# An expert-choice router that picks in two halves of the sequences, in one block with the experts

## What was changed

The router becomes a class whose parts are called from the expert block, so that there is one block and no barrier between them. Its buffers of half 0 and half 1 are separate. PE makes the logits of half 0 ahead of the rest of half 1; DVE picks half 0 alone, with each step waiting for the one before it, and the softmax steps of half 1 between its rounds. POOL starts the gathers of part 0 of expert 0 on the slots of half 0. DVE picks half 1 after that, with the two low-half splits of expert 0's part 0 between its rounds, and PE turns half 1's picks after the first gate and value of expert 0. The turning of part 1's rows moves later in expert 0. The store of `h` to the output comes after the stores of the normalised rows. The router takes the expert block's PSUM banks, and a buffer `gap` that nothing reads stands among those that stay.

```diff
--- before
+++ after
...
+class Router:
...
+    def __init__(self, sp, room, c, h, stats, xn_d, out, slot_i, slot_w, weights, r1_d, r2_d, banks):
+        sp.sb("gap", [P, 424])
+        self.p_r1, self.p_logit, self.p_rows, self.p_slot = banks[2:5], banks[5], banks[6], banks[7]
+        self.norm = Norm(sp, c, h, stats.mv, None, None, False, banks[0:2] + banks[6:8], whole=True, room=room)
+        self.x_hi, self.x_lo = room.sb("x_hi", [P, K, T], F32R), room.sb("x_lo", [P, K, T], F32R)
...
+    def sync(self, sync):
+        norm, weights = self.norm, self.weights
+        sync.dma_start(self.r1[:], self.r1_d).then_inc(self.small_in, 16)
+        sync.dma_start(self.r2[:], self.r2_d).then_inc(self.small_in, 16)
+        weights.load12(sync, weights.w12_d[0])
+        weights.load3(sync, weights.w3_d[0])
+        for i in range(CH):
+            sync.wait_ge(norm.xn_ok, 4 * i + 4)
+            sync.dma_start(self.xn_d[4 * i:4 * i + 4].rearrange("s b f -> b s f"), norm.xn[:, 4 * i:4 * i + 4, :])\
+                .then_inc(self.xn_stored, 16)
+        sync.dma_start(self.out.rearrange("s b f -> b s f"), self.h[:]).then_inc(self.h_stored, 16)
+
+    def tensor(self, pe):
...
+        def logits(i):
+            pe.wait_ge(self.act1_ok, i + 1)
+            for s in range(4 * i, 4 * i + 4):
+                mm = pe.matmul(self.p_logit[:, s * E1:(s + 1) * E1], self.act1[:, s * P:(s + 1) * P], self.r2[:],
+                               start=True, stop=True)
+            if i % 2:
+                mm.then_inc(self.logits_made, 1)
+
+        def turn_rows(i):
+            pe.wait_ge(self.logits_ok, i + 1)
+            if i == 0:
+                pe.wait_ge(self.norm.lo_ok, S)
+            pe.transpose(self.p_rows[:, i * P:(i + 1) * P], self.logit[i][:], self.c["ident"][:])\
+                .then_inc(self.rows_made, 1)
+
...
+        self.norm.tensor(pe, beside)
+        logits(1)
+        hidden(2, 2)
+        turn_rows(0)
+        for q in range(3):
+            hidden(3, q)
+        for i in range(2, CH):
+            logits(i)
+        turn_rows(1)
+        self.turn_slots(pe, 0)
+
+    def turn_slots(self, pe, i):
+        pe.wait_ge(self.twice_ok, 2 * i + 2)
+        for a in range(2):
+            n = 2 * i + a
+            mm = pe.transpose(self.p_slot[:, n * P:(n + 1) * P], self.twice[i][:, a, :, :]
+                              .rearrange("p r c -> p (r c)"), self.c["ident"][:])
+        mm.then_inc(self.slots_made, 1)
+
+    def scalar(self, act):
...
+        def exp(i):
+            act.wait_ge(self.shifted, i + 1)
+            act.activation(self.prob[i][:], self.prob[i][:], ACT.Exp).then_inc(self.exped, 1)
+
...
+        self.norm.scalar(act, beside)
+        for i in range(2):
+            self.weights.cut_hi(act, 0, 0, i)
+        exp(0)
+        for i in range(2, CH):
+            silu(i)
+        self.weights.cut_hi(act, 0, 0, 2)
+        exp(1)
+
+    def copy_logits(self, dve, i):
+        dve.wait_ge(self.logits_made, i + 1)
+        dve.tensor_copy(self.logit[i][:], self.p_logit[:, i * P:(i + 1) * P]).then_inc(self.logits_ok, 1)
+
+    def shift(self, dve, i):
+        rows = self.p_rows[:, i * P:(i + 1) * P]
+        dve.wait_ge(self.rows_made, i + 1)
+        self.chain(dve.tensor_reduce(self.row[i][:], rows, axis=X, op=ALU.max))
+        dve.tensor_scalar(self.prob[i][:], rows, self.row[i][:], None, ALU.subtract).then_inc(self.shifted, 1)
+
+    def normalise(self, dve, i):
+        chain, prob, row = self.chain, self.prob[i], self.row[i]
+        dve.wait_ge(self.exped, i + 1)
+        chain(dve.tensor_reduce(row[:], prob[:], axis=X, op=ALU.add))
+        chain(dve.reciprocal(row[:], row[:]))
+        chain(dve.tensor_scalar(prob[:], prob[:], row[:], None, ALU.mult))
+
+    def pick(self, dve, i, between):
+        chain, prob, row, best, best_i = self.chain, self.prob[i], self.row[i], self.best[i], self.best_i[i]
+        for r in range(CAP // 8):
+            cols = slice(8 * r, 8 * r + 8)
+            chain(dve.max(best[:, cols], prob[:]))
+            chain(dve.max_index(best_i[:, cols], best[:, cols], prob[:]))
+            chain(dve.match_replace(prob[:], best[:, cols], prob[:], -1.0))
+            if r in between:
+                between[r]()
+        chain(dve.tensor_reduce(row[:], best[:], axis=X, op=ALU.add))
+        chain(dve.tensor_scalar_add(row[:], row[:], 1e-9))
+        chain(dve.reciprocal(row[:], row[:]))
+        chain(dve.tensor_scalar(best[:], best[:], row[:], None, ALU.mult))
+        both = [P, 2, CAP]
+        dve.tensor_copy(self.twice[i][:, 0], best[:].unsqueeze(1).to_broadcast(both)).then_inc(self.twice_ok, 1)
+        dve.tensor_copy(self.twice[i][:, 1], best_i[:].unsqueeze(1).to_broadcast(both)).then_inc(self.twice_ok, 1)
+
+    def vector(self, dve, cut_first):
+        self.norm.vector(dve)
+        self.chain = Chain(dve, self.steps)
+        self.copy_logits(dve, 0)
+        self.shift(dve, 0)
+        self.normalise(dve, 0)
+        self.pick(dve, 0, {3: lambda: self.copy_logits(dve, 1), 4: lambda: self.shift(dve, 1),
+                           6: lambda: self.normalise(dve, 1)})
+        self.slots(dve, 0)
+        self.pick(dve, 1, {5: lambda: cut_first(0), 6: lambda: cut_first(1)})
+
+    def slots(self, dve, i):
+        four = slice(4 * i, 4 * i + 4)
+        dve.wait_ge(self.slots_made, i + 1)
+        dve.wait_ge(self.base_ok, 2)
+        for odd in range(2):
+            rows = slice(CAP * odd, CAP * odd + CAP)
+            src = self.p_slot[rows, 2 * i * P:2 * (i + 1) * P].rearrange("p (a b odd e) -> p a b odd e", a=2, odd=2, e=E1)
+            dve.tensor_copy(self.slot_w[rows, four, :], src[:, 0, :, odd, :]).then_inc(self.slots_ok, 1)
+            dve.tensor_tensor(self.slot_i[rows, four, :], src[:, 1, :, odd, :],
+                              self.base[rows, four].unsqueeze(2).to_broadcast([CAP, 4, E1]), ALU.add)\
+                .then_inc(self.slots_ok, 1)
 
 
...
@@ -1908,7 +1923,13 @@
         keep = Space(nc, outer, "f1")
         slot_i, slot_w = keep.sb("slot_i", [P, NB, E1], I32), keep.sb("slot_w", [P, NB, E1])
         weights = Weights(keep, w12_d, w3_d)
-        build_router(nc, c, h, stats, xn_d, out, slot_i, slot_w, weights, r1_d, r2_d)
+        p_gate = [keep.ps(f"p_gate{i}", [P, BANK]) for i in range(2)]
+        p_value = [keep.ps(f"p_value{i}", [P, BANK]) for i in range(2)]
+        p_y = [keep.ps(f"p_y{i}", [P, BANK]) for i in range(HALF - 1)]
+        p_turn = keep.ps("p_turn", [P, BANK])
+        with ExitStack() as early:
+            router = Router(Space(nc, outer, "router"), Space(nc, early, "router"), c, h, stats, xn_d, out, slot_i, slot_w,
+                            weights, r1_d, r2_d, p_gate + p_value + [p_turn] + p_y)
         ctx = outer.enter_context(ExitStack())
         sp = Space(nc, ctx, "f1")
 
...
@@ -1935,6 +1952,10 @@
         added = [sp.sem(f"added{i}") for i in range(NB)]
         block = ctx.enter_context(nc.Block())
 
+        def first(e, cc):
+
+            return isinstance(e, int) and e == 0 and cc == 0
+
         def run(engine, expert):
 
             expert(0, 0, True)
@@ -1945,6 +1966,7 @@
 
         @block.sync
         def _(sync):
+            router.sync(sync)
             with sync.Fori(1, E1) as e:
                 sync.wait_ge(w_lo_ok, 3 * e - 1)
                 weights.load12(sync, w12_d[bass.ds(e, 1)].squeeze(0))
@@ -1972,8 +1994,13 @@
                     pool.indirect_dma_start(out=out_rows, out_offset=slots(e, b), in_=y[cc][:, q, :], in_offset=None,
                                             compute_op=ALU.add).then_inc(added[b], 16)
 
+            router.gpsimd(pool)
+            pool.wait_ge(router.xn_stored, 16 * CH)
+            pool.wait_ge(router.logits_made, router.HALVES)
             for cc in range(2):
+                pool.wait_ge(router.slots_ok, 4 * cc + 4)
                 gather(0, cc)
+            pool.wait_ge(router.h_stored, 16)
             for e in range(E1):
                 for cc in range(2):
                     if e + 1 < E1:
@@ -2015,20 +2042,31 @@
                     for f in range(M1):
                         expand(par, cc, n, f, 0, p_gate, silu_ok, gate_made)
                         expand(par, cc, n, f, 1, p_value, hid_ok, value_made)
-                        if cc == 0 and f % 2:
+                        if first(e, cc):
+                            if f == 0:
+                                router.turn_slots(pe, 1)
+                            if f == 3:
+                                turn(e, 1, 0)
+                        elif cc == 0 and f % 2:
                             turn(e, 1, f // 2)
                         elif more and f % 2:
                             turn(e + 1, 0, f // 2)
+                    if first(e, cc):
+                        pe.wait_ge(router.slots_ok, 4 * router.HALVES)
                     wait(pe, y_ok, 4 * n)
                     pe.wait_ge(hid_lo_ok, 4 * n + 3)
                     for q in range(HALF - 1):
```

(122 more changed lines are left out.)

## The program it belongs to

```python
# S = 16 sequences of 128 tokens of 256 features; 16 experts, 64 tokens of each sequence to each expert
def _L1_ffn_ref(hidden_states, router_w1, router_w2, w1, w2, w3):
    ...
    router_logits = jax.nn.silu(hidden_states @ router_w1) @ router_w2
    expert_probs = jax.nn.softmax(router_logits.transpose(0, 2, 1), axis=-1)
    expert_weights, token_indices = jax.lax.top_k(expert_probs, cap)
    expert_weights = expert_weights / (expert_weights.sum(-1, keepdims=True) + 1e-09)
    expert_inputs = jax.vmap(lambda h, i: h[i])(hidden_states, token_indices)
    gate = jax.nn.silu(jnp.einsum('becd,edf->becf', expert_inputs, w1))
    value = jnp.einsum('becd,edf->becf', expert_inputs, w2)
    expert_out = jnp.einsum('becf,efd->becd', gate * value, w3)
    weighted = expert_out * expert_weights[..., None]
    ...
    output = jax.vmap(combine)(token_indices, weighted)
    return output
...
h = h + _L1_ffn_ref(_layernorm(h, axis=-1), ...)
```

## The kernel as it stood

| | us |
|---|---|
| time before, median of 3 runs (lowest to highest) | 1492.73 (1492.54 to 1497.89) |
| the profiled execution's own time | 1499.11 |
| its span in the trace | 1497.4 |
| PE busy in the span | 1342.0 (90%) |
| DVE / ACT / POOL busy in the span | 921.0 (62%) / 635.6 (42%) / 491.4 (33%) |
| mean granted TensorE clock | 0.939 of full speed |

### Profiler output for the unedited kernel

How to read it: one execution, slowest core, us unless ns; L and a number is a source line. 1 busy time by engine, 2 the same in 40 slices (tenths; PEclk the granted TensorE clock), 3 DMA queues, 4 the chain that set the end, 5 groups by cost and what they waited for, 6 DMA issues and landing times. The chain is left out here.

```text
span 1497.4 us, 26234 instructions
## 1 busy us (share of the span) xinstructions
PE 1342.0 (90%) x9072; PEld 1167.8 (78%) x9072; DVE 921.0 (62%) x1967; ACT 635.6 (42%) x1174; POOL 491.4 (33%) x423
## 2 busy tenths in 40 slices
PE   6899999999698984589999846999999999999996
PEld 5689999998577773478887735888888888888885
DVE  4657888889876555758777873444554444445542
ACT  2344444444333441224444342545545545445542
POOL 4300000000114663400000023666666556666653
PEclk9899999999856997599999976999999999999998
DMA  4000000000233225100000042445555444454432
GB/s 134 18 8 15 9 15 8 0 1 1 85 114 99 85 86 161 52 15 2 1 2 2 1 159 84 101 105 119 109 106 115 105 98 98 102 102 102 102 56 29
DMA packets 51479, 97.45 MB, mean 65 GB/s; under 512 B 8705, under 2 KB 35842, under 8 KB 48962
## 3 DMA queue, kind: packets, MB, share of 16 engines
q0 software_dynamic: 29088, 45.91, 16.0%
q1 hardware_dynamic: 22306, 50.42, 10.3%
HBM read 68.12 MB, written 28.18 MB: 64 GB/s over the span
## 5 line engine op out<-in xcount | busy, mean ns | idle before, releaser
L1972 POOL DMA_INDIRECT out<-f_y,f_slot_i x128 | 211.5, 1652 | 196.9 <-ACT f_y L2074 169.8
L1963 POOL DMA_INDIRECT f_rows<-xn_rows,f_slot_i x128 | 137.3, 1072 | 53.6 <-issue 35.0
L2113 DVE TENSOR_TENSOR f_hid<-f_p_value,f_silu 128x512 f32<-128x512 f32 x128 | 88.3, 690 | 105.8 <-PE f_p_value L71 105.8
L71 PE MATMUL f_p_y<-f_w_hi,f_hid_hi 128*128 128x256 f32 x512 | 149.4, 292 | 0.0
L2065 ACT CAST f_hid_hi<-f_hid 128x512 fp32r<-128x512 f32 x128 | 79.4, 621 | 154.4 <-DVE f_hid L2113 154.4
L71 PE MATMUL f_p_y<-f_w_lo,f_hid_hi 128*128 128x256 f32 x512 | 143.3, 280 | 0.0
L71 PE MATMUL f_p_y<-f_w_hi,f_hid_lo 128*128 128x256 f32 x512 | 143.2, 280 | 0.0
L2118 DVE TENSOR_TENSOR f_hid_lo<-f_hid,f_hid_hi 128x512 fp32r<-128x512 f32 x128 | 88.8, 693 | 69.2 <-ACT f_hid_hi L2065 66.5
L910 POOL MEMSET f_tri_f<- 128x128 f32 x1 | 0.2, 204 | 329.5 <-POOLq L119 329.5
L71 PEld LDWEIGHTS f_p_y<-f_w_hi,f_hid_hi 128*128 128x128 f32 x512 | 96.2, 188 | 4.3 <-ACT f_y L2074 1.4
L71 PEld LDWEIGHTS f_p_y<-f_w_hi,f_hid_lo 128*128 128x128 f32 x512 | 97.5, 190 | 0.0
(11 more groups left out here) (388 smaller groups left out, 4014.6 us busy)
## 6 DMA issues: line engine op xcount, KB each, us to landing
f_w<-in_f_w SPq DMA_DIRECT2D x16, 1024.0 KB
f_w<-in_f_w SPq DMA_DIRECT2D x16, 512.0 KB, 5.3
f_w_raw<-in_f_w SPq DMA_DIRECT2D x9, 512.0 KB, 5.3
a_w_raw<-in_a_w SPq DMA_DIRECT2D x8, 256.0 KB, 2.6
xn_rows<-f0a_ln_xn SPq DMA_DIRECT2D x4, 512.0 KB, 6.2
f_x_hi<-y_rows SPq DMA_DIRECT2D x8, 256.0 KB, 5.4
f_x_lo<-y_rows SPq DMA_DIRECT2D x8, 256.0 KB, 5.7
out<-all_h SPq DMA_DIRECT2D x1, 2048.0 KB, 11.8
```

The costliest lines, as they stand in the source:

```text
L71: mm = pe.matmul(out, lhs, rhs, start=first and n == 0, stop=last and n == len(pairs) - 1)
L1963: pool.indirect_dma_start(out=rows[cc][:, q, :], out_offset=None, in_=rows_d, in_offset=slots(e, HALF * cc + q)).then_inc(rows_in[cc], 16)
L1972: pool.indirect_dma_start(out=out_rows, out_offset=slots(e, b), in_=y[cc][:, q, :], in_offset=None, compute_op=ALU.add).then_inc(added[b], 16)
L2113: dve.tensor_tensor(hid[f % 2][:], p_value[f % 2][:], silu[f % 2][:], ALU.mult)\
```

## Measured

New time over old: 0.9965, so close to no change.

With the change the kernel took 1490.18 us (median of 22 runs, 1487.99 to 1494.06) against 1494.77 us (median of 22, 1492.09 to 1498.71): a ratio of 0.9965, 95% interval 0.9956 to 0.9974, or about 5.2 us less (3.9 to 6.6). The forecast was 1487.0 us within 1482.5 to 1493.0, and 5.8 us less.

The account below looks back on a forecast made before the run. DVE was taken to pace the serial stretch before expert 0, with PE busy all the time from its second part; 7.9 us gained less 2.1 lost gave 5.8 off 1492.7, so 1487.0 us, within 1482.5 to 1493.0.

Parts of the forecast that it names:

- the work ahead of expert 0: Serial stretch before expert 0, paced by DVE: PE is busy from expert 0's second part, so an earlier start ends as much earlier.
- The sum, 5.8 us: Whole kernel: gather 7.9 us earlier less 2.1 us lost behind it, 5.8 us saved of 1492.7.
- The gather's start: Expert 0's first gather, at 905.48 us before the change, would go out some 7.9 us earlier.
- the losses behind it: After the first gather: 0.9 us before the first gate and 1.2 us in expert 0, 2.1 us together.
- The start of the picks: Router, half 0: picks would start at 884.3 us instead of 888.4, 4.1 us earlier.
- A round of picks: Half 0's picks: some 1.07 us each, eight in 8.5 instead of 11.66 us; 3.1 saved, half 1's softmax gives 1.6 back.
- From the end of the rounds to the first gather: Between picks and first gather: without the barrier and with half the turning, 5.4 us shrinks to about 3.1, 2.3 saved.
- From the gather to the first gate: Before expert 0's first gate: DVE's splits between half 1's rounds would cost some 0.9 us.
- In expert 0's first part: Expert 0: turning half 1's picks and the later second gather would cost another 1.2 us.
- The strongest way to the other side: The 31 remaining parts: rearranged buffers and the longer block slow each by 0.4 us, about 12 us, a time near 1499.

## Review

### Why the prediction was right, and which of its terms were off

**The outcome and its cause.** The time fell by 0.35% by the ratio of the runs (0.9965), about 5.2 us; the medians went from 1494.77 to 1490.18 us. Two things make it. The gathers of expert 0 start on the picks of sequences 0 to 7 alone, 35.0 us after the router's first instruction instead of 41.2, and this brings expert 0's second part forward by 6.1 us. And the unused buffer keeps the experts at 17.7 us a part: without it the gathers were as early, but a part took 18.0 us, 9.4 us more over 31 parts than with it (557.8 against 548.4), and the kernel came out 0.4% slower than before (ratio 1.004, 1.0024 to 1.0056). With the single block and the buffer, but both halves picked together, the first gather came at 43.2 us and the ratio was 1.0009 (0.9995 to 1.0023): in that form, merging the blocks gains nothing by itself.

**That the work ahead of expert 0 counts in full, as PE is busy from there on: right.** The 6.1 us that expert 0's second part is early are 5.4 us at the end of the profiled span and about 5.2 us by the ratio. Most of the difference is 0.8 us that the 31 parts after the first took more (548.4 against 547.6 us). Whether they belong to the change is not shown: with GpSimd's weight cuts held back these parts took 547.7 us, with the unused buffer 2048 bytes longer 548.7, in one trace each.

**The sum, 5.8 us: right in all, by errors that met, and in part by luck.** The gather's start was put 7.9 us earlier and came 6.2 us earlier; the losses behind it were put at 2.1 us and were 0.1 us; about 1 us of that gap is PE's clock, which rose earlier than before. The forecast time of 1487.0 us lies 3.2 us under the measured one mainly because it starts from 1492.7 us, the median of three runs, where 22 runs gave 1494.77. The terms:

- The start of the picks was put 4.1 us earlier and was 3.5. VectorE's scaling of the first half, which reads and writes the on-chip memory (SBUF), took 1.73 us and ended 0.1 us behind GpSimd's second weight cut, the split that makes the low half of expert 0's weights; with that cut held back it took 0.28 us. The prediction had not looked at what GpSimd does beside the new, earlier steps. The Trainium skill, "SBUF — State Buffer", section "SBUF: two separate sides", says that VectorE and GpSimd share one pair of ports there as an exclusive lock for a whole instruction, when VectorE's operation runs in a two-port mode or has two inputs there and GpSimd's reads there. With that rule the trace agrees: 1.73 us beside the cut, 0.28 us without it, and the picks' maximum, with one input, stayed at 0.29 us beside GpSimd's third cut. Whether the scaling ran in a two-port mode no run here shows.
- A round of picks, with each step waiting for the one before, was put at 1.07 us and took 1.12; the eight rounds with the other half's softmax between them took 10.5 us against 11.7 for both halves before. That saved 1.1 us, where 1.5 were forecast (3.1 less 1.6).
- From the end of the rounds to the first gather 2.3 us were to be saved, and 1.6 were (5.4 to 3.8). The new value was put at 3.1 us from no row. Without a barrier 0.8 us still pass from the last slot at 892.86 to the gather at 893.70, and with both halves picked together in one block, in split steps, about 5.2 us passed from the end of the rounds to the gather. So most of the 1.6 seems to come from working on one half and little from the missing barrier; no run here removed the barrier alone.
- From the gather to the first gate 0.9 us were to be lost to VectorE's splits between the rounds of the second half, and 0.3 were.
- In expert 0's first part 1.2 us were to be lost to the turning of the second half's picks and the later second gather, and none were: 20.35 us before, 20.25 after. PE does wait for the second gather, but the granted clock went from half to full (1.2 to 2.4 GHz) 3.0 us after the first gate, where before it took 5.1 us; the first gate and value took 4.24 us instead of 5.19. With GpSimd held back the clock again took 5.1 us, and the part took 21.1 us: 0.8 us were lost there, and a gather that was 0.9 us earlier changed nothing at the end of that part. So the loss is real, somewhat smaller than forecast, and an earlier rise of the clock, which the prediction did not have, paid for it.

**The strongest way to the other side that was named, 0.4 us more for each of 31 parts by the rearranged buffers: not what happened, and close to what the buffer prevents.** Without it a part took 0.3 us more. With the buffer moved so that only the gathered rows, token weights and split inputs were shifted by 1696 bytes, six gate or value matmuls took 1.40 us instead of 1.37, a part took 17.79 us, and the ratio was 0.9995. With the buffer 2048 bytes longer the parts stayed at 17.70 us and the ratio at 0.9959 (0.9942 to 0.9977). So a shift by 1696 bytes counts in these runs, and one by 2048 does not. But it is not the place of a product's own inputs alone: with only the first buffers shifted the third product was faster than with the change (5.68 against 5.89 us in one part of each), and in nine parts of the changed kernel itself some gate and value matmuls took 1.40 us too. Why PE's matmuls are slower is open; no run here looked inside one.

### What to carry to other kernels

Where a serial stretch of selection feeds a stage that keeps PE busy all the time, let that stage start on the part of the selection that it needs first, and follow the chain through the second part, as it soon becomes what the stage waits for. When a change moves buffers, compare the mean time of a repeated piece of work far from the change (here a part of an expert, 17.7 against 18.0 us) before judging the change itself: a shift of 1696 bytes was worth more than the reordering. When steps move earlier, ask what the other engines do at the new time, GpSimd beside VectorE above all.

### What the runs showed of the hardware

- The same float32 matmuls of 512 columns, at the full clock and with PE always busy, mostly took 1.37 us for six with the buffers where the change has them, and 1.40 us throughout with the moving input and the buffers ahead of it 1696 bytes lower; a shift by 2048 bytes made no difference. Over 31 parts the shift of all the experts' buffers cost 9.4 us against the changed kernel, that of the first ones alone 3.1 us.
- A VectorE scaling of 128 x 128 float32 took 1.73 us beside a GpSimd subtraction and 0.28 us without one. With both halves picked together two such scalings took 0.75 and 1.74 us, each ending less than 0.1 us behind a subtraction.
- The clock rose 3.0 us after the first gate in one execution and 5.1 us after it in another that had done nearly the same ahead of it. The first twelve matmuls took 4.24 us in the one and 5.18 us in the other; the 0.94 us are as much as the head start that was under test.
